# A graph-attention layer and a mixture of experts on one core: the order of a split, extra TensorE products, and two ring sizes

## The chip, the cores and the metric

## What is computed

The input is 64 graphs of 128 nodes with 128 features each, and an adjacency matrix for each graph. The reference does two residual steps:

```
x = x + gnn(layernorm(x), adj)      # per graph: Wh = h W; e = leaky_relu(s1[i] + s2[j]), masked by adj;
                                    # softmax over j; attention @ Wh
x = x + ffn(layernorm(x))           # per row: 8 expert logits, softmax, best two experts;
                                    # sum of weight * (gelu(x W1 + b1) W2 + b2), H = 256
```

## The kernel before, in words

Everything is float32. The work has two stages, one after the other, and each engine has its own queue, written out by hand; semaphores tie the queues together.

**The graph stage** goes over eight groups of eight graphs (`NG` = 8). For group g TensorE turns x (`turn_x`, L1219, two halves of four graphs, into the two banks of the PSUM tile `q_ps`), ScalarE copies each half to SBUF (`copy_xT`, L394), TensorE projects it (`project`, L1234) and ScalarE copies the result, scaled, to `wh` (`copy_wh`, L401). Two columns of it are s1 and s2. DVE splits them into a rounded part and a rest (`split_s`, L592), TensorE turns the split columns (L1255, into `q_ps`), ScalarE copies them as `s_rows` (`copy_s`, L420), and TensorE forms the scores of the group in `q_ps` (`score`, L1246: for each half two products that bring in the mask, L1261 and L1262, then one with `s_rows` as weights, L1263, and four with it as data, L1266). ScalarE copies the scores out, DVE does leaky ReLU and the negated row maximum (`softmax_shift`, L616, lines L607 and L612), ScalarE exp (`exp`, L433), TensorE turns the probabilities (L1275) and multiplies them with `wh` (L1283) in `attend` (L1270). DVE then divides, adds x and computes norms, the router and the class of each row (28 pairs of experts), TensorE counts ranks (`count_ranks`, L1288, in the first bank of `q_ps`), ScalarE copies the ranks out (`copy_rank`, L462), DVE turns them into a row's place, and POOL scatters the rows to HBM sorted by class (`sort_rows`, L336, eight scatters for a group).

These steps are staggered. In step i of DVE's loop (L1039) stand the rows of group i, `softmax_shift(i + 1)`, `split_s(i + 2)`, and the norms and routing. In step i of TensorE's loop (L1310) stand `score(i + 1)`, `attend(i)`, `count_ranks(i - 2)`, `turn_x(i + 3)` and `project(i + 3)`; the last three groups have no x to turn. ScalarE's loop (L496) starts with `copy_s(i + 1)` and then `exp(i)`. After the loop comes the last routing on DVE alone, the table of tiles (`turn_table`, L1319, and `copy_table`, L518) and the last count of ranks.

**The expert stage** goes over `NT` = 91 tiles of 128 sorted rows; each tile has one pair of experts. For tile n SP loads the rows into a ring of `XR` = 8 buffers (L281 to L288; from tile 8 on it waits until the store of eight tiles back has landed), ScalarE normalises them (`normalise`, L549, three tiles ahead), TensorE turns them (`turn`, L1336), ScalarE copies them (`copy_xnT`, L531), TensorE does the first layer (`up`, L1342) with weights that DVE has copied to a ring of `WR` = 3 pairs (`fetch_pair`, L837), ScalarE does gelu (`gelu`, L538), TensorE the second layer (`down`, L1358), DVE combines both experts' outputs with the rows (`combine`, L1162), and POOL scatters the result to the output (`store_tile`, L343). TensorE's queue has for each n: turn(n + 2), up(n + 1), down(n). DVE's loop (L1174) has for each n: fetch_pair(n + 2), a piece of the table for the tiles from 21 on (`late_1` to `late_12`, spread over the first eleven tiles), combine(n). POOL's loop (L380) puts one scatter of the last group's rows behind each of the first six stores.

Of the kernel before, what the change touches and what calls it, by code (L numbers as in the profile page):

```python
# [13 lines left out]
P = 128  # L14
GB = 8
# [15 lines left out]
XR = 8  # L31
WR = 3
NO_TOKEN = 1 << 20
# [8 lines left out]
def build(nc, x, adj, W, a, gate_w, gate_b, W1, b1, W2, b2, out, sorted_rows):  # L42
# [7 lines left out]
    with ExitStack() as ctx:  # L50
# [44 lines left out]
        pair_w = sb("pair_w", [P, WR, 2, W2C])  # L95
# [128 lines left out]
        OS = 2  # L224

# [160 lines left out]
        def _(act):  # L386
# [7 lines left out]
            def copy_xT(g, h):  # L394
                act.wait_ge(xT_done, 2 * g + h + 1)
# [24 lines left out]
            def copy_s(g):  # L420
                act.wait_ge(s_done, g + 1)
                if g >= 1:
                    act.wait_ge(scores_done, 2 * g)
                nc.scalar.activation(s_rows[:, :], q_ps[0:32, 0:P], ACT.Copy).then_inc(s_ready, 1)
# [71 lines left out]
            for i in range(NG):  # L496
# [14 lines left out]
                if i + 3 < NG:  # L511
                    copy_xT(i + 3, 0)
                    copy_xT(i + 3, 1)
# [24 lines left out]
            def gelu(n):  # L538
# [3 lines left out]
                for k in range(2):  # L542
                    for c in range(HC):
                        q = k * HC + c
                        last = nc.scalar.activation(hid[:, n % WR, q, :], wh_ps[:, n % WR, q * P:(q + 1) * P], ACT.Gelu,  # L545
                                                    bias=pair_w[:, n % WR, k, B1 + c:B1 + c + 1])
# [14 lines left out]
            for n in range(NT):  # L561
# [5 lines left out]
                if n == 11:  # L567
                    copy_table(1)

        @block.vector  # L570
        def _(dve):
# [265 lines left out]
            def fetch_pair(n):  # L837
                if n >= WR:
                    dve.wait_ge(hid_ready, n - WR + 1)
                for k in range(2):  # L840
                    e = nc.values_load(entry(n, 1 + k), engines=[mybir.EngineType.DVE], min_val=0, max_val=E - 1,
                                       skip_runtime_bounds_check_because=BOUNDED)
                    last = nc.vector.tensor_copy(pair_w[:, n % WR, k, :], experts[:, bass.ds(e, 1), 0:W2C])  # L843
# [195 lines left out]
            for i in range(NG):  # L1039
# [6 lines left out]
                else:  # L1046
                    rows_and_first(i)
                if i + 1 < NG:
                    softmax_shift(i + 1)
                if i + 2 < NG:  # L1050
                    split_s(i + 2)
# [40 lines left out]
            fetch_pair(1)  # L1092
            slots(NG - 1)
# [80 lines left out]
            for n in range(NT):  # L1174
                if n + 2 == NE:
                    dve.wait_ge(table_ready, 2)
                if n + 2 < NT:
                    fetch_pair(n + 2)
# [20 lines left out]
                combine(n)  # L1199

        @block.tensor
        def _(pe):
            def keep_busy(count):
                for _ in range(count):
                    nc.tensor.matmul(q_ps[:, 0:512], ones_bf[:, 0:P], ones_bf[:, :], start=True, stop=True)

# [12 lines left out]
            def turn_x(g):  # L1219
                pe.wait_ge(x_loaded[g % XB], 16 * (g // XB) + 16)  # L1220
                for h in range(2):
# [12 lines left out]
            def project(g):  # L1234
# [4 lines left out]
                for k in range(GB):  # L1239
                    if k % 4 == 0:  # L1240
                        pe.wait_ge(xT_ready, 2 * g + 1 + k // 4)
                    dst, o = bank(wh_ps, k)
                    last = nc.tensor.matmul(dst[:, o * WE:(o + 1) * WE], xT[:, k, :], w_ext[:, :], start=True, stop=True)  # L1243
                last.then_inc(wh_done, 1)

            def score(g):  # L1246
# [8 lines left out]
                nc.tensor.transpose(q_ps[0:32, 0:P], s_cols[:, :, :, :].bitcast(F32).rearrange("n h w g -> n (h w g)"),  # L1255
                                    ident[:, :]).then_inc(s_done, 1)
                pe.wait_ge(s_ready, g + 1)
# [157 lines left out]
```

## Time and profile before

| | before |
| --- | --- |
| runs shown | 411.97 us median of 3 (411.75 to 414.87) |
| profiled execution | 411.06 us, span 409.2 us |
| graph stage | to about 186 us of the span |
| expert stage | from about 186 us on |
| busy: TensorE, its weight loads, DVE, ScalarE, POOL | 79%, 71%, 59%, 61%, 44% of the span |
| chain that ended last | TensorE 65%, DVE 14%, ScalarE 5%, no known cause 4% |

The busy shares are averages over the two stages. In the rows below a time in brackets is how long the engine stood idle before the instruction, with what ended it; "issue" is idle time for which the profile shows no cause. PE is TensorE, PEld its weight load, ACT ScalarE, SPq the load queue of SyncE. The ends of TensorE's products are modelled, their starts are measured.

### The profile page before, as it was taken

To read this page: it belongs to the slowest core of one execution; us is meant where nothing else is said; L and a number is where in the kernel's file an instruction comes from. 1 tells how busy PE (TensorE), PEld (TensorE's weight loads), DVE (VectorE), ACT (ScalarE), POOL (GpSimd) and SP (SyncE) were. 2 spreads that over 40 slices of the span, in tenths; PEclk is the share of its full clock that TensorE was granted. 3 is DMA by queue.
4 is the path that set the end of the run, shared out by engine and by line. 5 is a ranking of instruction groups with operands and counts; after the bars stand their busy time and mean duration, and the time that the engine had idled before them with its cause. 6 is when DMAs were issued, how large, how long until landed. Compare 5 with 4: busy or idle time off the path is not lost.

```text
span 409.2 us, 9357 instructions
## 1 busy us (share of the span) xinstructions
PE 322.4 (79%) x2349; PEld 289.5 (71%) x2356; DVE 243.4 (59%) x1056; ACT 248.2 (61%) x796; POOL 178.2 (44%) x203
## 2 busy tenths in 40 slices
PE   7797979956865932327768999999999999999980
PEld 4576657744744721116767999989999999999970
DVE  4646496974828396662537566656655566566640
ACT  3665665734546340025637888788877787888840
POOL 5847000436060625763554444444444444444440
PEclk9968586888586668556999999999999999999995
DMA  7962030409410101122112121212212211122100
GB/s 205 302 172 81 22 104 7 125 32 213 76 53 1 53 13 42 47 75 54 47 59 61 55 67 52 55 50 66 69 55 64 59 52 50 51 53 62 37 2 0
DMA packets 42231, 28.07 MB, mean 69 GB/s; under 512 B 5188, under 2 KB 40030, under 8 KB 42182
## 3 DMA queue, kind: packets, MB, share of 16 engines
q1 hardware_dynamic: 37222, 18.69, 18.8%
q0 software_dynamic: 4960, 8.80, 6.9%
q8 instruction: 22, 0.36, 0.4%
q14 instruction: 27, 0.22, 0.2%
HBM read 16.78 MB, written 12.23 MB: 71 GB/s over the span
## 4 chain that ended last, share of the span: by engine, by line
PE 65%; DVE 14%; issue 5%; ACT 5%; another core or an unknown queue 4%; POOL 3%; DMA 1%; POOLq 0%; DVEq 0%; ACTq 0%
PE at_ps L1371 22%; PE wh_ps L1350 19%; PE at_ps L1283 3%; PE at_ps L1369 3%; PE q_ps L1275 3%; PE wh_ps L1243 3%; PE q_ps L1340 3%; DVE rows L634 2%; PE q_ps L1266 2%; DVE lrelu L607 2%; PE q_ps L1263 2%; PE q_ps L1261 1%; ACT hid L545 1%; PE q_ps L1231 1%
## 5 line engine op out<-in xcount | busy, mean ns | idle before, releaser
L345 POOL DMA_INDIRECT out_x<-o_sb,xt x91 | 89.5, 984 | 114.3 <-DVE o_sb L1170 107.2
L545 ACT ACTIVATE hid<-wh_ps,pair_w 128x128 f32<-128x128 f32 x364 | 103.6, 368 | 19.9 <-PE wh_ps L1350 19.3
L1371 PE MATMUL at_ps<-experts,hid 128*128 x728 | 111.1, 287 | 0.0
L1350 PE MATMUL wh_ps<-xnT,pair_w 128*128 128x128 f32 x728 | 98.9, 280 | 7.7 <-DVE pair_w L843 7.5
L338 POOL DMA_INDIRECT sorted_rows<-rows,pos x64 | 62.0, 969 | 95.6 <-DVE pos L835 78.1
L1371 PEld LDWEIGHTS at_ps<-experts,hid 128*128 128x128 f32 x728 | 95.9, 192 | 2.4
L1350 PEld LDWEIGHTS wh_ps<-xnT,pair_w 128*128 128x128 f32 x728 | 90.1, 195 | 8.7 <-DVE pair_w L843 8.2
L843 DVE COPY pair_w<-experts 128x258 f32 x182 | 54.6, 300 | 27.9 <-issue 18.9
L1167 DVE SCALAR_TENSOR_TENSOR o_sb<-at_ps,xt 128x128 f32<-128x128 f32 x91 | 31.9, 351 | 61.5 <-PE at_ps L1371 59.0
L554 ACT ACTIVATE xn<-xt 128x128 f32<-128x128 f32 x91 | 44.4, 489 | 11.9 <-DMA xt<-sorted_rows 6.8
L1369 PE MATMUL at_ps<-experts,ones_bf 65*128 x182 | 40.8, 224 | 3.7 <-ACT hid L545 3.0
L535 ACT ACTIVATE xnT<-q_ps 128x128 f32<-128x128 f32 x91 | 25.4, 279 | 16.4 <-PE q_ps L1340 10.4
L1170 DVE SCALAR_TENSOR_TENSOR o_sb<-at_ps,xt,o_sb 128x128 f32<-128x128 f32 x91 | 32.0, 351 | 3.2
L1283 PE MATMUL at_ps<-wh,probsT 128*128 128x139 f32 x128 | 27.6, 393 | 3.9 <-issue 3.3
L1283 PEld LDWEIGHTS at_ps<-wh,probsT 128*128 128x128 f32 x128 | 25.6, 288 | 6.3 <-issue 5.0
L626 DVE RECIPROCAL rowinv<-at_ps 128x3 f32<-128x3 f32 (+1 forms) x24 | 4.1, 172 | 39.9 <-PE at_ps L1283 37.3
L1340 PE MATMUL q_ps<-ident,xn 128*128 128x128 f32 x91 | 25.3, 280 | 1.8 <-ACT xn L554 1.8
L1243 PE MATMUL wh_ps<-w_ext,xT 128*128 128x146 f32 x128 | 22.2, 338 | 2.9 <-ACT xT L398 2.9
L1243 PEld LDWEIGHTS wh_ps<-w_ext,xT 128*128 128x128 f32 x128 | 20.6, 231 | 4.9 <-issue 3.3
L1275 PE MATMUL q_ps<-ident,probs 128*128 128x128 f32 x64 | 14.4, 382 | 11.6 <-ACT probs L439 7.9
L468 ACT ACTIVATE rank<-q_ps 128x252 f32<-128x252 f32 x8 | 3.0, 380 | 33.5 <-PE q_ps L1298 17.9
L1369 PEld LDWEIGHTS at_ps<-experts,ones_bf 65*128 65x128 bf16 x182 | 18.0, 99 | 5.5 <-issue 5.4
(198 smaller groups left out, 420.5 us busy)
## 6 DMA issues: line engine op xcount, KB each, us to landing
xt<-sorted_rows SPq DMA_DIRECT2D x91, 66.5 KB
xin<-in_x SPq DMA_DIRECT2D x8, 512.0 KB, 4.7
adj_sb<-in_adj SPq DMA_DIRECT2D x8, 512.0 KB
sorted_rows<-no_row SPq DMA_DIRECT2D x1, 1862.0 KB, 18.1
out_x<-o_sb,xt POOLq DMA_INDIRECT x91
experts<-in_L_ffn_W SPq DMA_DIRECT2D x1, 1024.0 KB, 8.7
experts<-in_L_ffn_W SPq DMA_DIRECT2D x2, 512.0 KB, 8.9
sorted_rows<-rows,pos POOLq DMA_INDIRECT x64
```

The source lines that it names most:

```text
L338: nc.gpsimd.indirect_dma_start(out=sorted_rows, out_offset=bass.IndirectOffsetOnAxis(ap=pos[:, t:t + 1], axis=0), in_=rows[:, t, :], in_of ...
L345: nc.gpsimd.indirect_dma_start(out=out_v, out_offset=bass.IndirectOffsetOnAxis(ap=xt[:, n % XR, TOK:TOK + 1].bitcast(I32), axis=0), in_=o_ ...
L545: last = nc.scalar.activation(hid[:, n % WR, q, :], wh_ps[:, n % WR, q * P:(q + 1) * P], ACT.Gelu, bias=pair_w[:, n % WR, k, B1 + c:B1 + c ...
L554: nc.scalar.activation(xn[:, n % 2, :], t[:, 0:P], ACT.Identity, bias=t[:, SHIFT:SHIFT + 1], scale=t[:, RSTD:RSTD + 1]).then_inc(xn_ready, 1)
L843: last = nc.vector.tensor_copy(pair_w[:, n % WR, k, :], experts[:, bass.ds(e, 1), 0:W2C])
L1170: nc.vector.scalar_tensor_tensor(out=o_sb[:, n % XR, :], in0=at_ps[:, n % 2, P:2 * P], scalar=t[:, CWB:CWB + 1], in1=o_sb[:, n % XR, :], o ...
L1243: last = nc.tensor.matmul(dst[:, o * WE:(o + 1) * WE], xT[:, k, :], w_ext[:, :], start=True, stop=True)
L1283: last = nc.tensor.matmul(dst[:, o * (WK + 1):(o + 1) * (WK + 1)], probsT[:, k, :], wh[:, g % WB, k, :], start=True, stop=True)
L1340: nc.tensor.transpose(q_ps[:, (n % 2) * 512:(n % 2) * 512 + P], xn[:, n % 2, :], ident[:, :]).then_inc(xnT_done, 1)
L1350: last = nc.tensor.matmul(wh_ps[:, n % WR, q * P:(q + 1) * P], pair_w[:, n % WR, k, c * P:(c + 1) * P], xnT[:, n % 2, :], start=True, stop ...
L1369: nc.tensor.matmul(at_ps[:, n % 2, cols], ones_bf[0:65, 0:P], b2_rows, start=True, stop=False)
L1371: last = nc.tensor.matmul(at_ps[:, n % 2, cols], hid[:, n % WR, k * HC + c, :], experts[:, bass.ds(e, 1), W2C + c * P:W2C + (c + 1) * P], ...
```

## The change

- `split_s(i + 2)` goes ahead of `softmax_shift(i + 1)` in DVE's loop. The turned s columns go to the second bank of `q_ps`; `score` issues the two mask products of the first half before it waits for `s_rows`.
- From group 3 on `turn_order` puts the second half of x first, in the turn, the copy and the projection.
- `keep_busy_later` issues products of 128x512 of ones whose result is not used: 6 before the scores of group 7, 12 before the attention of group 7, 16 before the last count of ranks.
- `XR` is 12 instead of 8.
- DVE's loop in the expert stage has combine(n) first, then the copy of pair n + 3, then the piece of the late table; three pairs are copied ahead of the loop, the ring of pairs has `PR` = 4 buffers, and the late table is turned and copied at tile 13 instead of 11.

```
-XR = 8
+XR = 12
 WR = 3
+PR = 4
...
+        def turn_order(g):
+            return (0, 1) if g < 3 else (1, 0)
...
-                nc.scalar.activation(s_rows[:, :], q_ps[0:32, 0:P], ACT.Copy).then_inc(s_ready, 1)
+                nc.scalar.activation(s_rows[:, :], q_ps[0:32, 512:512 + P], ACT.Copy).then_inc(s_ready, 1)
...
             def fetch_pair(n):
-                if n >= WR:
-                    dve.wait_ge(hid_ready, n - WR + 1)
+                if n >= PR:
+                    dve.wait_ge(hid_ready, n - PR + 1)
...
+                if i + 2 < NG:
+                    split_s(i + 2)
                 if i + 1 < NG:
                     softmax_shift(i + 1)
-                if i + 2 < NG:
-                    split_s(i + 2)
...
             fetch_pair(1)
+            fetch_pair(2)
             slots(NG - 1)
...
             for n in range(NT):
-                if n + 2 == NE:
+                combine(n)
+                if n + 3 == NE:
                     dve.wait_ge(table_ready, 2)
-                if n + 2 < NT:
-                    fetch_pair(n + 2)
+                if n + 3 < NT:
+                    fetch_pair(n + 3)
                 if n == 0:
                     late_1()
...
-                combine(n)
...
+            def keep_busy_later(count):
+                pe.wait_ge(wh_ready, NG)
+                for _ in range(count):
+                    nc.tensor.matmul(wh_ps[:, 0, :], ones_bf[:, 0:P], ones_bf[:, :], start=True, stop=True)
...
-                for h in range(2):
+                for h in turn_order(g):
...
-                pe.wait_ge(s_ready, g + 1)
                 pe.wait_ge(mask_ready, g + 1)
                 for h in range(2):
                     cols = slice(h * 512, (h + 1) * 512)
                     nc.tensor.matmul(q_ps[:, cols], mask_rows[:, :], ones_bf[0:32, :], start=True, stop=False)
                     nc.tensor.matmul(q_ps[:, cols], mask_diag[:, :], mask[:, g % 2, cols], start=False, stop=False)
+                    if h == 0:
+                        pe.wait_ge(s_ready, g + 1)
...
             for i in range(NG):
+                if i + 3 == NG + 1:
+                    keep_busy_later(6)
                 if i + 1 < NG:
                     score(i + 1)
+                if i + 3 == NG + 2:
+                    keep_busy_later(12)
                 attend(i)
...
             turn_table(0)
+            keep_busy_later(16)
             count_ranks(NG - 1)
...
-                if n == 11:
+                if n == 13:
                     turn_table(1)
```

## Rows read from the trace of the kernel before

**Rows 1.** Chain of waits, whole span: start us, length us, what.

```profile
154.93 6.92 another core or an unknown queue
...
224.12 0.89 PE wh_ps L1350 x8
...
262.24 0.89 PE wh_ps L1350 x8
...
394.00 0.89 PE wh_ps L1350 x8
```

**Rows 2.** Timeline, groups 0 and 1: start us, length us, engine, line, operation, [idle before].

```profile
40.84 0.40 PE L1255 MATMUL q_ps<-ident,s_cols 128*32 128x128 f32 x1 [2.29 <-DVE s_cols L599]
...
41.59 0.60 PE L1261 MATMUL q_ps<-ones_bf,mask_rows 32*128 32x512 bf16 x1 [0.36 <-ACT s_rows L424]
...
54.20 1.28 DVE L607 SCALAR_TENSOR_TENSOR lrelu<-scores 128x512 f32<-128x512 f32 x2
...
57.03 0.28 PE L1255 MATMUL q_ps<-ident,s_cols 128*32 128x128 f32 x1 [1.80 <-DVE s_cols L599]
```

**Rows 3.** Timeline, groups 2 and 3.

```profile
69.98 1.07 PE L1231 MATMUL q_ps<-ident,xin 128*128 128x128 f32 x8 [0.56 <-ACT rank L468]
...
73.45 0.27 PE L1255 MATMUL q_ps<-ident,s_cols 128*32 128x128 f32 x1
...
76.99 1.46 PE L1275 MATMUL q_ps<-ident,probs 128*128 128x128 f32 x8
...
87.66 1.24 PE L1231 MATMUL q_ps<-ident,xin 128*128 128x128 f32 x8 [4.50 <-ACT rank L468]
```

**Rows 4.** Timeline, group 5.

```profile
127.67 1.14 ACT L391 ACTIVATE mask<-adj_sb,half_col 128x1024 bf16<-128x1024 int32 x1
128.06 1.28 DVE L607 SCALAR_TENSOR_TENSOR lrelu<-scores 128x512 f32<-128x512 f32 x2
...
130.89 0.39 PE L1255 MATMUL q_ps<-ident,s_cols 128*32 128x128 f32 x1 [3.68 <-DVE s_cols L599]
...
131.49 2.43 ACT L439 ACTIVATE probs<-lrelu,less_max 128x128 f32<-128x128 f32 x8
...
136.64 1.97 PE L1275 MATMUL q_ps<-ident,probs 128*128 128x128 f32 x8
```

**Rows 5.** Waits, whole span: who waits for whom, us in total, times, longest.

```profile
PE q_ps L1275 <- ACT probs L439: 7.9, 1, 7.9
PE wh_ps L1350 <- DVE pair_w L843: 7.5, 3, 2.8
...
ACT xn L554 <- DMA xt<-sorted_rows: 6.8, 9, 1.4
```

**Rows 6.** Waits of SP's own queue, same columns.

```profile
SPq L287 <- DMA out_x<-o_sb,xt: 35.6, 30, 3.0
```

**Rows 7.** Stretches: us, busy by engine, TensorE's granted clock, DMA share, GB/s.

```profile
125.97:129.38 3.41, 1.24 (x12) 0.83 (x10) 3.41 (x17) 2.13 (x7) 0.00 (x0) 1.00 0.00 0
129.38:139.60 10.22, 7.89 (x27) 5.60 (x29) 6.61 (x41) 5.29 (x15) 5.65 (x6) 0.50 0.10 33
...
153.30:160.10 6.80, 2.60 (x24) 2.17 (x22) 5.33 (x33) 0.42 (x2) 5.27 (x6) 1.00 0.19 55
```

**Rows 8.** Groups of instructions by line: count | busy us, mean ns | idle before.

```profile
L338 POOL DMA_INDIRECT sorted_rows<-rows,pos x64 | 62.0, 969 | 95.6 <-DVE pos L835 78.1 <-issue 17.1 <-DVE o_sb L1170 0.3
L843 DVE COPY pair_w<-experts 128x258 f32 x182 | 54.6, 300 | 27.9 <-issue 18.9
```

**Rows 9.** Timeline of TensorE, end of the graph stage.

```profile
155.23 0.67 PE L1298 MATMUL q_ps<-rank,ident 128*128 128x252 f32 x2
...
170.66 1.44 PE L1326 MATMUL wh_ps<-ident,tile_cols 128*1 128x128 f32 x6
181.57 0.39 PE L1294 MATMUL q_ps<-chosen,earlier 128*128 128x252 bf16 x1 [9.47 <-DVE small L808]
...
182.64 1.19 PE L1298 MATMUL q_ps<-rank,ident 128*128 128x252 f32 x2
```

**Rows 10.** Timeline of TensorE near the start: products of 128x512 of ones.

```profile
11.34 1.03 PE L1205 MATMUL q_ps<-ones_bf 128*128 128x512 bf16 x4
```

More of the change, by code:

```diff
@@ L94, in build @@
         experts = sb("experts", [P, E, WCOLS])
-        pair_w = sb("pair_w", [P, WR, 2, W2C])
+        pair_w = sb("pair_w", [P, PR, 2, W2C])
         xin = sb("xin", [P, XB, GB, P])
@@ L394, in copy_xT @@
             def copy_xT(g, h):
-                act.wait_ge(xT_done, 2 * g + h + 1)
+                act.wait_ge(xT_done, 2 * g + 1 + turn_order(g).index(h))
                 if g >= 1:
@@ L511, in _ @@
                 if i + 3 < NG:
+                    copy_xT(i + 3, 1)
                     copy_xT(i + 3, 0)
-                    copy_xT(i + 3, 1)
                 if i >= 1:
@@ L545, in gelu @@
                         last = nc.scalar.activation(hid[:, n % WR, q, :], wh_ps[:, n % WR, q * P:(q + 1) * P], ACT.Gelu,
-                                                    bias=pair_w[:, n % WR, k, B1 + c:B1 + c + 1])
+                                                    bias=pair_w[:, n % PR, k, B1 + c:B1 + c + 1])
                 last.then_inc(hid_ready, 1)
@@ L842, in fetch_pair @@
                                        skip_runtime_bounds_check_because=BOUNDED)
-                    last = nc.vector.tensor_copy(pair_w[:, n % WR, k, :], experts[:, bass.ds(e, 1), 0:W2C])
+                    last = nc.vector.tensor_copy(pair_w[:, n % PR, k, :], experts[:, bass.ds(e, 1), 0:W2C])
                 last.then_inc(pair_ready, 1)
@@ L1238, in project @@
                     pe.wait_ge(setup_act, 3)
[L1239 to L1243, printed above, removed]
+                for h in turn_order(g):
+                    pe.wait_ge(xT_ready, 2 * g + 1 + turn_order(g).index(h))
+                    for k in range(4 * h, 4 * h + 4):
+                        dst, o = bank(wh_ps, k)
+                        last = nc.tensor.matmul(dst[:, o * WE:(o + 1) * WE], xT[:, k, :], w_ext[:, :], start=True, stop=True)
                 last.then_inc(wh_done, 1)
@@ L1254, in score @@
                     pe.wait_ge(rank_ready, g - 3)
-                nc.tensor.transpose(q_ps[0:32, 0:P], s_cols[:, :, :, :].bitcast(F32).rearrange("n h w g -> n (h w g)"),
+                nc.tensor.transpose(q_ps[0:32, 512:512 + P], s_cols[:, :, :, :].bitcast(F32).rearrange("n h w g -> n (h w g)"),
                                     ident[:, :]).then_inc(s_done, 1)
-                pe.wait_ge(s_ready, g + 1)
                 pe.wait_ge(mask_ready, g + 1)
@@ L1349, in up @@
                         q = k * HC + c
-                        last = nc.tensor.matmul(wh_ps[:, n % WR, q * P:(q + 1) * P], pair_w[:, n % WR, k, c * P:(c + 1) * P],
+                        last = nc.tensor.matmul(wh_ps[:, n % WR, q * P:(q + 1) * P], pair_w[:, n % PR, k, c * P:(c + 1) * P],
                                                 xnT[:, n % 2, :], start=True, stop=True)
@@ L1381, in _ @@
             for n in range(NT):
-                if n == 11:
+                if n == 13:
                     turn_table(1)
```

## The prediction

> **What bounds the kernel now.** I read the chain of waits first, since it says which engine's work ends last in each stretch. It falls in two. From 224 us on it is TensorE alone, one tile after another, at a pitch of (262.24 - 224.12) / 18 = 2.118 us [rows 1]; nothing can be won there but gaps. Tile 12 starts at 224.12 and tile 90 at 394.00: 169.88 us for 78 pitches of 2.118 = 165.2, so 4.7 us are gaps. Before 186 us the chain goes back and forth between DVE, ScalarE and TensorE, group by group, and has pieces that the profile puts down to nothing it knows, the longest 6.92 us at 154.93 [rows 1]. So I then read the timeline of single groups. In groups 0 and 1 TensorE stands idle for 2.29 and 1.80 us ahead of the turn of the split s columns and names DVE's split as what it waited for; the split stands behind leaky ReLU and row maximum on DVE, which began at 54.20 for a turn at 57.03 [rows 2]. After the turn it idles another 0.36 us until ScalarE has copied s. From group 2 on the split is no longer the last thing: the turn follows at once on the projection (no idle time is shown at 73.45), and TensorE idles earlier, 0.56 us before turning x, until ScalarE has copied the ranks out of the same bank (at 87.66 it is 4.50 us) [rows 3]. In group 5 there is no x left to turn and the split is last again: 3.68 us idle before 130.89 [rows 4]. Last I read the lists of waits for the expert stage: ScalarE waits 6.8 us in 9 places for rows to land, SP's load queue waits 30 times for a store to land, which frees a buffer of the ring, and TensorE waits three times, 7.5 us in all, for first layers that DVE has not copied yet [rows 5, 6].
>
> **Split first.** Nothing is added; two small DVE instructions move ahead of four large ones. In groups 0 and 1 the turn can start when the projection ends, which is 2.29 and 1.80 us earlier. The products of the mask no longer wait for the copied s, which hides the 0.36 us [rows 2]. Together 2.65 + 2.16 = 4.8 us. What is late next is exp: ScalarE's copy of s stood ahead of exp in its queue and is now early, while leaky ReLU and maximum start some 0.4 us later, behind the split. That is hidden so long as exp ends before the scores do; where the scores become faster than exp, exp is the floor. DVE's split now waits for ScalarE's copy of the projection with all of the softmax queued behind it; in these groups that copy is done before DVE arrives, and I price the wait at nothing; if the cover failed, the whole DVE chain would slip by the same time.
>
> In group 5 the mask is finished at 127.67 + 1.14 = 128.81. The score's first product now starts 0.75 us after the turn at 130.89 (the step from 40.84 to 41.59 [rows 2]), so at 131.64; it can start at 128.85, 2.8 us earlier. The floor is exp: it can begin near 130.3 instead of 131.49 and takes 2.43, so the second half of the probabilities can be turned at about 132.7, while now it is turned 0.98 after 136.64, at 137.6 [rows 4]. The gain is capped at 4.9 us.
>
> **Idle products.** Four take 1.03 us at full clock [rows 10]; at half the clock I take double. Six cost 1.55 to 3.1, twelve 3.1 to 6.2, sixteen 4.1 to 8.2 us. The six stand behind group 3's ranks and must be over by 128.5, when the new split is ready; the clock was at full speed until 129.38 and at half from there [rows 7], so they start near 127.2 at full clock and end near 128.75, beside the mask: cost nothing, at half clock up to 1.6 us. The twelve stand in a wait of 7.9 us for exp [rows 5]: nothing. What they buy: the scores of group 5 take 136.64 - 130.89 = 5.75 us at half clock, those of group 2 took 76.99 - 73.45 = 3.54 at full [rows 3, 4]; 2.2 us, which the cap cuts to 2.1. Ends 0 and 2.1; I take 2.1, since the six end where the scores begin. The sixteen follow the turned table, whose products end near 172.1, and end between 176.2 and 180.3, ahead of the last count of ranks at 181.57, so they delay nothing. That count takes 2.26 us now; its last two products take 1.19 against 0.67 at full clock [rows 9], so full clock would save 2.26 x (1 - 0.67 / 1.19) = 1.0, and about as much again in the first tile's first layer. Ends 0 and 2.0; I take 1.0, since the gap to be bridged, 1.3 to 5.4 us, lies on both sides of one that the clock outlasted: TensorE's work before ended at 155.90 and full clock was granted up to 160.1 [rows 7, 9].
>
> **Halves turned.** From group 3 the second half of x is turned first, into the bank that the ranks don't use. That takes 0.56 us of idle time from groups 2, 3 and 4, and the mask's early start 0.36: 0.92 each. I count it whole in group 2 and by half in 3 and 4, where signals come late and the copy of x stands behind that of the ranks on ScalarE: 1.8 us, ends 0.9 and 2.8.
>
> **Ring of 12.** A load waits for the store of twelve tiles back, four pitches (8.5 us) more room; SP's queue has nothing else in it. The eight late tiles of the expert stage make up the 4.7 us, and ScalarE's waits for landing rows are about as long [rows 1, 5, 6]. Ends 0 and 4.7; I take 4.7. Four more loads are issued at once at the stage's start.
>
> **DVE's order.** I follow the queue: before it is copy 2, combine 0, copy 3, combine 1; after it is combine 0, copy 3, combine 1, copy 4, with copy 2 put ahead of the loop. Copy n+3 stands between combine n and combine n+1 in both. Only copy 2 (two of 0.30 us [rows 8], ahead of the last slots) and the steps of the late table move, the latter one tile later, and so does its turn on TensorE and its copy on ScalarE. The fourth buffer takes away a wait that combine n has already made good. Nothing on the path: 0, ends -1 and +1. The 7.5 us of waiting for first layers [rows 5] therefore stay.
>
> **Sum.** 4.8 + 2.8 + 2.1 + 1.0 + 1.8 + 4.7 = 17.2 us off the profiled execution's 411.06, which is 393.9. The median of the runs shown is 411.97, 0.9 above, so I predict 394.8, rounded to 395.
>
> **Rivals.** (a) Late signals set the pace: with the scatters of sorted rows on POOL (64, 969 ns each, in bursts of eight [rows 8]) signals of all engines arrive late; 4.50 us at 87.66 and 6.92 at 154.93 [rows 1, 3] lie in such bursts. If those set the time of groups 3 to 5 and of the tail, the 4.9 of group 5, the 1.0 of the tail and 0.9 of groups 3 and 4 are lost: 401.6. For it: the size of these pieces; against it: group 5's wait of 3.68 us lies outside a burst. (b) The idle products don't hold the clock: 3.1 lost, 397.9. The Trainium skill, "TensorE: Matmul & The Clock Gate", section "The HAM clock gate", calls half speed the default that activity lifts; by that the sixteen are worth nothing if the wait behind them is long, and the forecast would be 1.0 more. The trace agrees that idle stretches end at half clock. (c) The ring doesn't help, because a late landing comes from the DMA engines and not from the wait: 4.7 lost, 399.5. (d) The title is right about DVE and my reading of the queue wrong: the three waits go too, 395 - 7.5, near 387. (e) Slower: the loads issued together delay the pairs of store and scatter on POOL at the start of the expert stage, and with them the signals on which DVE's copies hang. Three of the first twelve tiles now pay 7.5 / 3 = 2.5 us each; the gain of 17.2 is eaten when seven more do, and all nine others paying gives 395 + 22.5 = 417. Against it: SP issues them one by one. The Trainium skill, "DMA: Bandwidth & Descriptors", section "SWDGE vs HWDGE vs iDMA", says that a DMA engine takes turns between the queues of both kinds, which speaks for (e); no run here shows it yet. (f) Several of these together leave no change.
>
> **How the numbers follow.** Forecast 0.36, (a) 0.25, (b) 0.11, (c) 0.06, (d) 0.06, (e) 0.08, (f) 0.08. A change under 1% (4.1 us) is about what can't be told from none. Faster than 407.9 are the forecast and (a) to (d): 0.84; same 0.08; slower 0.08. The range runs from (d), 387, to 405: (a) with group 2's and the forecast's low bounds (0.9 and 2.5 of the ring) on top. The forecast's own range is 391 to 400.
>
> **What would show it.** Right: no wait of TensorE for the split in groups 0, 1 and 5; score products ahead of the copied s; at most one late tile after tile 12; full clock in group 5's scores. The three waits for first layers should remain; if they are gone, DVE's order was read wrongly. If groups 3 and 4 keep their length and pieces of unknown cause grow, (a) holds. The forecast is wrong if the expert stage starts later than about 176 us, or if tiles 0 to 12 take over 5 us longer than now.

## The result, and the profile after

The changed kernel takes 397.94 us (median of 10 runs, 396.75 to 401.27); in the same session the kernel before takes 411.19 us (median of 10). The ratio is 0.9688, with a 95% interval of 0.9651 to 0.9725: 13 us faster, and 3 us above the 395 us of the forecast. The profiled execution took 397.28 us, span 395.5 us.

The time lies inside the stated range, but 13.2 us came off and not the 17.2 of the sum, and most of its terms did not come out. To see that I cut the graph stage at the first reciprocal of each group's row sums on DVE ("stretch g" runs from that of group g to that of group g + 1; stretch 7 ends with the first layer of tile 0) and the expert stage at the first layers of tiles 0, 14 and 90. All of these are starts in the timelines. What the prediction calls the scores of group 5 are those formed in stretch 5, the program's `score(7)`.

| stretch | before | after | change | forecast |
| --- | --- | --- | --- | --- |
| 0, 1 | 16.22, 16.08 | 13.10, 12.79 | -3.1, -3.3 | -2.65, -2.16 |
| 2 | 13.83 | 14.03 | +0.2 | -0.9 |
| 3 | 22.64 | 22.73 | +0.1 | -0.46 |
| 4 | 20.88 | 12.05 | **-8.8** | -0.46 |
| 5 | 18.76 | 18.14 | **-0.6** | **-4.9** |
| 6 | 12.11 | 15.30 | **+3.2** | 0 |
| 7 (tail) | 31.98 | 32.66 | +0.7 | -1.0 |
| tiles 0 to 14 | 41.66 | 42.82 | +1.2 | 0 |
| tiles 14 to 90 | 165.65 | 162.76 | -2.9 | -4.7 (from tile 12) |

The timeline of TensorE in stretches 0 and 1 (start us, length us, engine, line, operation, idle before in brackets) answers to [rows 2]:

```profile
38.12 0.27 PE L1265 MATMUL q_ps<-ident,s_cols 128*32 128x128 f32 x1
38.32 0.38 PE L1270 MATMUL q_ps<-ones_bf,mask_rows 32*128 32x512 bf16 x1
...
43.44 1.76 PE L1286 MATMUL q_ps<-ident,probs 128*128 128x128 f32 x8 [2.22 <-ACT scores L434]
...
51.48 0.27 PE L1265 MATMUL q_ps<-ident,s_cols 128*32 128x128 f32 x1
...
56.18 1.11 PE L1286 MATMUL q_ps<-ident,probs 128*128 128x128 f32 x8 [1.60 <-ACT scores L434]
```

The waits for the split (2.29 and 1.80 us) are gone, and the first mask product starts 0.20 us after the turn instead of 0.75. It also takes 0.38 us instead of 0.60: the scores ran at half clock before and run at full clock now. What TensorE waits for next is ScalarE's copy of the scores, and that copy stands behind exp in ScalarE's queue and starts as exp ends:

```profile
40.37 2.44 ACT L443 ACTIVATE probs<-lrelu,less_max 128x128 f32<-128x128 f32 x8 [1.68 <-DVE less_max L616]
42.72 1.05 ACT L434 ACTIVATE scores<-q_ps 128x512 f32<-128x512 f32 x2
```

The timeline around the six idle products and the scores of stretch 5 answers to [rows 4]:

```profile
109.67 0.67 PE L1309 MATMUL q_ps<-rank,ident 128*128 128x252 f32 x2
111.40 1.47 PE L1215 MATMUL wh_ps<-ones_bf 128*128 128x512 bf16 x5 [1.06 <-ACT x_gate L420]
117.27 0.40 PE L1265 MATMUL q_ps<-ident,s_cols 128*32 128x128 f32 x1 [4.40 <-DVE s_cols L603]
...
122.96 1.97 PE L1286 MATMUL q_ps<-ident,probs 128*128 128x128 f32 x8
```

The split is late again, 4.40 us of it, although it now stands first. DVE and ScalarE in the same microseconds, and POOL beside them, show why:

```profile
111.93 0.18 DVE L630 RECIPROCAL rowinv<-at_ps 128x3 f32<-128x3 f32 x1 [1.68 <-remote]
115.51 0.17 DVE L630 RECIPROCAL rowinv<-at_ps 128x2 f32<-128x2 f32 x1 [2.14 <-remote]
116.35 0.38 ACT L472 ACTIVATE rank<-q_ps 128x252 f32<-128x252 f32 x1 [5.00 <-remote]
```

```profile
104.75 0.96 POOL L342 DMA_INDIRECT sorted_rows<-rows,pos  x1 [10.03 <-DVE pos L839]
106.01 0.96 POOL L342 DMA_INDIRECT sorted_rows<-rows,pos  x1 [0.30 <-issue]
...
113.58 0.96 POOL L342 DMA_INDIRECT sorted_rows<-rows,pos  x1 [0.30 <-issue]
```

The count of ranks for which ScalarE waits at 116.35 ended on TensorE at 109.67 + 0.67 = 110.34. Its signal came 6 us later, when POOL's eight scatters, at a pitch of 1.26 us, were over. The profile calls such a releaser "remote". In the program this copy waits for TensorE and DVE, and not for POOL. The Trainium skill, "Perfetto Trace Analysis", section "Summary: the profiler window per engine type", says that the propagation of a semaphore lies outside the window that the profile gives an instruction; the trace agrees, since nothing on TensorE shows these 6 us.

An earlier split alone would not have helped here. In ScalarE's queue the mask of the last group stands behind the late copy of the ranks, and the first product of the scores waited for that mask:

```profile
116.77 1.14 ACT L395 ACTIVATE mask<-adj_sb,half_col 128x1024 bf16<-128x1024 int32 x1
117.96 0.60 PE L1270 MATMUL q_ps<-ones_bf,mask_rows 32*128 32x512 bf16 x1 [0.30 <-ACT mask L395]
```

The list of waits over the whole span (who waits for whom, us in total, times, longest) answers to [rows 5, 6]:

```profile
ACT rank L472 <- remote: 22.9, 4, 6.9
DVE rowinv L630 <- remote: 7.1, 3, 3.3
```

Before, the ranks waited 15.5 us in this way in three places, now 22.9 us in four. These four copies start 1.56, 1.81, 1.81 and 1.70 us after the last scatter of a burst ended (at 80.78, 116.35, 132.81 and 149.31): these signals were held up until a burst was over. In the page's chain, pieces of no known cause grew from 4% to 6% of the span:

```profile
PE 60%; DVE 17%; another core or an unknown queue 6%; ACT 5%; issue 4%; POOL 3%; DMA 1%; POOLq 0%; DVEq 0%; ACTq 0%
```

In the expert stage the costliest groups (line, count, busy us, mean ns, idle before) show that the landing rows are no longer waited for, while TensorE still waits now and then for a first layer that DVE has not copied:

```profile
L1366 PE MATMUL wh_ps<-xnT,pair_w 128*128 128x128 f32 x728 | 99.9, 282 | 3.3 <-DVE pair_w L847 1.8
...
L558 ACT ACTIVATE xn<-xt 128x128 f32<-128x128 f32 x91 | 44.0, 485 | 0.1
```

### The profile page after: what moved, and what is told of

It is laid out like the page before. It is cut to its first block, busy times and chain, and to the rows that moved or that the text cites. A ratio compares the mean times of both kernels' runs of the same rounds, so it can differ in the third digit from the quotient of the medians.

```text
span 395.5 us, 9416 instructions
## 1 busy us (share of the span) xinstructions
PE 322.3 (81%) x2381; PEld 290.2 (73%) x2390; DVE 243.3 (62%) x1056; ACT 248.4 (63%) x796; POOL 178.2 (45%) x203
## 4 chain that ended last, share of the span: by engine, by line
PE 60%; DVE 17%; another core or an unknown queue 6%; ACT 5%; issue 4%; POOL 3%; DMA 1%; POOLq 0%; DVEq 0%; ACTq 0%
PE at_ps L1387 23%; PE wh_ps L1366 22%; PE q_ps L1356 3%; PE at_ps L1385 3%; DVE rows L638 3%; PE at_ps L1294 2%; PE q_ps L1286 2%; DVE bn L658 2%; PE wh_ps L1253 2%; ACT probs L443 2%; DVE less_max L616 1%; ACT wh L417 1%; DVE lrelu L611 1%; DMA xin<-in_x 1%
## 5 line engine op out<-in xcount | busy, mean ns | idle before, releaser
L549 ACT ACTIVATE hid<-wh_ps,pair_w 128x128 f32<-128x128 f32 x364 | 103.8, 369 | 30.2 <-PE wh_ps L1366 27.6
L1387 PE MATMUL at_ps<-experts,hid 128*128 x728 | 112.9, 291 | 0.0
L1366 PE MATMUL wh_ps<-xnT,pair_w 128*128 128x128 f32 x728 | 99.9, 282 | 3.3 <-DVE pair_w L847 1.8
L1387 PEld LDWEIGHTS at_ps<-experts,hid 128*128 128x128 f32 x728 | 97.6, 195 | 2.4
L1366 PEld LDWEIGHTS wh_ps<-xnT,pair_w 128*128 128x128 f32 x728 | 91.4, 197 | 4.6 <-DVE pair_w L847 2.0
L472 ACT ACTIVATE rank<-q_ps 128x252 f32<-128x252 f32 x8 | 3.1, 389 | 38.2 <-remote 22.9
L443 ACT ACTIVATE probs<-lrelu,less_max 128x128 f32<-128x128 f32 x64 | 19.5, 387 | 6.6 <-DVE less_max L616 6.6
L1253 PE MATMUL wh_ps<-w_ext,xT 128*128 128x146 f32 x128 | 20.8, 323 | 2.4 <-ACT xT L402 2.4
L1253 PEld LDWEIGHTS wh_ps<-w_ext,xT 128*128 128x128 f32 x128 | 19.5, 220 | 3.9 <-issue 2.2
L638 DVE SCALAR_TENSOR_TENSOR rows<-at_ps,rowinv,xin 128x128 f32<-128x128 f32 x64 | 21.6, 346 | 0.1
```

The lines of the kernel that those rows point to most:

```text
L638: last = nc.vector.scalar_tensor_tensor(out=rows[:, g * GB + k, 0:P], in0=src[:, o * (WK + 1):o * (WK + 1) + P], scalar=rowinv[:, k:k + 1] ...
L1366: last = nc.tensor.matmul(wh_ps[:, n % WR, q * P:(q + 1) * P], pair_w[:, n % PR, k, c * P:(c + 1) * P], xnT[:, n % 2, :], start=True, stop ...
L1387: last = nc.tensor.matmul(at_ps[:, n % 2, cols], hid[:, n % WR, k * HC + c, :], experts[:, bass.ds(e, 1), W2C + c * P:W2C + (c + 1) * P], ...
```

## The experiments

Each kernel was compared with the kernel before in its own session. Those of one session ran on one chip; the kernel before has a median of 411.31 us in the session of the first four, 405.38 in that of the next four, 406.50 in the fifth (the run with spaced scatters and the one after it) and 407.44 in the last, so ratios, and times within a session, are what can be compared. The stretches of the kernel before come from its one profile, the one that the prediction read.

### Parts taken out of the changed kernel

**Without the idle products.** The three calls are left out:

```
-                if i + 3 == NG + 1:
-                    keep_busy_later(6)
...
-                if i + 3 == NG + 2:
-                    keep_busy_later(12)
...
-            keep_busy_later(16)
```

> The changed kernel (397.9 us median) without its 34 idle products on TensorE; all else unchanged. The prediction's step: they hold the clock for group 5's scores (2.1 us) and for the last count of ranks (1.0 us), so 397.9 + 3.1 = 401.0. Rival, read from the trace after the change (group 7's scores from 117.27 on and the last count of ranks at 169.63 both ran at half clock in spite of the products ahead of them): they buy nothing and delay nothing, 397 to 399. The trace should then show both places at half clock as well.

Measured: 398.83 us, ratio 0.9705 (0.9642 to 0.9768). That is not told apart from the changed kernel's 0.9688; the 3.1 us of the forecast would be a ratio of about 0.976, which the interval just holds, so the trace has to decide. The windows of the scores, of the last group's attention and of the last count of ranks (us, length, busy time of TensorE, its weight loads, DVE, ScalarE, POOL, then TensorE's granted clock, DMA share, GB/s), first with the idle products:

```profile
117.27:122.96 5.69, 5.39 (x15) 3.04 (x15) 5.69 (x27) 3.71 (x11) 1.46 (x2) 0.50 0.03 12
...
137.62:139.90 2.28, 2.23 (x9) 1.83 (x10) 2.28 (x17) 1.71 (x5) 1.83 (x2) 0.50 0.09 30
...
169.63:171.90 2.27, 2.26 (x11) 1.45 (x11) 1.43 (x5) 0.00 (x0) 1.74 (x2) 0.50 0.38 91
```

and without them:

```profile
118.72:124.05 5.33, 4.86 (x15) 3.04 (x16) 5.33 (x23) 3.46 (x11) 1.09 (x2) 0.50 0.00 0
139.03:141.31 2.28, 2.23 (x9) 1.82 (x10) 2.28 (x17) 1.72 (x5) 1.83 (x2) 0.50 0.09 30
169.78:172.04 2.26, 2.26 (x11) 1.45 (x11) 1.34 (x4) 0.00 (x0) 1.74 (x2) 0.50 0.36 97
```

The same three places run at half clock either way: all 34 products buy nothing in this kernel.

**Ring of 8.** `XR = 8` in the changed kernel.

> The changed kernel with the ring of xt and o_sb buffers set back from 12 to 8. The prediction's step: a load waits for a store four pitches earlier again and the late tiles come back, 4.7 us: 402.6. Reading of the two traces: from tile 14 to tile 90 the gaps shrank from 4.7 to 1.8 us, so 2.9 us come back: 400.8. Rival: the landings are late for another reason and the ring is worth nothing: 398. In the trace ScalarE's waits for landing rows (11.9 us before, 0.1 after) come back in the first two cases and stay away in the last.

Measured: 400.03 us, ratio 0.9768 (0.9709 to 0.9827), 2 us above the changed kernel, though the intervals overlap. The waits for landing rows are back in the list (before the change they were 6.8 us; the 11.9 us named above are all idle time ahead of that instruction, whatever ended it):

```profile
ACT xn L558 <- DMA xt<-sorted_rows: 6.6, 11, 1.0
```

Tiles 14 to 90 take 164.59 us, 1.8 more than with the ring of 12. The ring's mechanism is as forecast, its size about half.

**DVE's expert loop as before.** Copies for tile n + 2 stand ahead of combine(n), with three buffers and the late table turned at tile 11:

```
-PR = 4
+PR = 3
...
-                combine(n)
-                if n + 3 == NE:
+                if n + 2 == NE:
...
-                if n + 3 < NT:
-                    fetch_pair(n + 3)
+                if n + 2 < NT:
+                    fetch_pair(n + 2)
...
+                combine(n)
```

> The changed kernel with DVE's expert loop as it was before: copies of first layers for tile n+2 ahead of combining tile n, three buffers, the late table turned at tile 11. The prediction's step: the queue's order is the same, so 397.9 with ends of -1 and +1. Rival (d): the order is what shortened the waits for first layers (7.5 us before, 1.8 after), so 5.7 us come back: 403.6.

Measured: 398.27 us, ratio 0.9698 (0.9646 to 0.9751): nothing, as forecast. TensorE's wait for first layers is 2.6 us in one place with the old loop and 1.8 in one with the new. So the order was not what shortened the 7.5 us of before. These waits change from kernel to kernel: with the new loop they are 6.0 us in three places with the ring of 8, and 0.6 us in two in the last run below, in which no late signal is listed. In this run's profile tiles 0 to 14 take 45.69 us, 2.9 more than in the changed kernel; the times don't show that.

**Halves in the old order.**

```
-            return (0, 1) if g < 3 else (1, 0)
+            return (0, 1)
...
-                    copy_xT(i + 3, 1)
                     copy_xT(i + 3, 0)
+                    copy_xT(i + 3, 1)
```

> The changed kernel with the halves of x turned in their old order in every group. The prediction's step: 0.92 us in group 2 and half of it in groups 3 and 4 come back, 1.8 us: 399.7, ends 398.8 and 400.7. Rival, read from the trace after the change (group 2 took 14.03 us against 13.83 before, and in group 3 the other half still waited 5.13 us for the copied ranks): the order only moves the wait from one half to the other, so 397.9 within 0.7.

Measured: 400.07 us, ratio 0.9771 (0.9710 to 0.9832); again the intervals overlap. The time is near the 399.7 us of the prediction's step, but not for its reason. The trace says where a difference can lie: stretch 2 takes 14.01 us (14.03 with the halves turned), so the 0.92 us that were forecast there don't exist; stretches 4 and 5 together take 33.2 instead of 30.2 us. In this run stretch 4 is the long one (19.9) and stretch 5 the short one (13.3), the other way round than in the changed kernel. That is not the 0.5 us of a shorter wait; a stretch that meets a burst of scatters at another moment fits it.

### Single parts put into the kernel before

**The split alone.** The two calls in DVE's loop change places, nothing else.

```
-                if i + 1 < NG:
-                    softmax_shift(i + 1)
                 if i + 2 < NG:
                     split_s(i + 2)
+                if i + 1 < NG:
+                    softmax_shift(i + 1)
```

> The kernel before (411.2 us median) with DVE's split of the s columns put ahead of leaky ReLU and row maximum, and nothing else of the change; the first product still waits for the copied s. The prediction's step, less the early mask (2 x 0.36): 2.29 + 1.80 in groups 0 and 1 and 2.8 in group 5, 6.9 us, so 404.3. Rival, read from the two traces (groups 4 and 5 traded time with the bursts of scatters): groups 0 and 1 get 4.1 us shorter as forecast, and what becomes of them depends on where the later groups meet the bursts, so 404 to 409 with group 5 not shorter by 2.8.

Measured: 400.83 us, ratio 0.9862 (0.9829 to 0.9895), that is 4 to 7 us off, and the 6.9 us lie at the end of the interval. But in stretch 5 TensorE still waits for the split, longer than the 3.68 us of [rows 4]:

```profile
118.96 0.40 PE L1255 MATMUL q_ps<-ident,s_cols 128*32 128x128 f32 x1 [6.30 <-DVE s_cols L599]
```

The gain came in stretches 0 and 1 (2.3 and 3.1 us) and in stretches 4 and 5 by 4.8 and 2.7, where the bursts lie elsewhere than before, while stretch 6 became 3.1 us and tiles 14 to 90 became 2.3 us longer, beside more waits for rows with the ring of 8 (ScalarE waits 17.0 us for landing rows in 16 places, before 6.8 in 9).

**The ring alone.** `XR = 12` in the kernel before.

> The kernel before with a ring of 12 and nothing else of the change. The prediction's step: 4.7 us from the late tiles, 406.5. Reading of the two traces: from tile 14 on 2.9 us, and nothing in the first tiles, 408.3. Rival: landings are late for another reason, 411.

Measured: 403.17 us, ratio 0.9938 (0.9913 to 0.9964), 1.5 to 3.5 us off. The 4.7 us of the forecast lie outside. In the trace tiles 14 to 90 take 161.76 instead of 165.65 us, 0.8 above 76 pitches of 2.118, so a ring of 12 can make that whole stretch nearly free of gaps; in the times less arrives.

### What makes the signals late

The long stretches 3, 5 and 6 of the changed kernel hold most of the remote waits, and bursts of eight scatters lie in each. Two kernels ask whether that is the cause: in the first the bursts are taken away from the graph stage.

```
-            for g in range(NG - 1):
-                pool.wait_ge(place_step, PL * (g + 1))
-                sort_rows(g * GB, (g + 1) * GB)
...
             pool.wait_ge(place_step, PL * NG)
-            sort_rows(last, last + 2)
+            sort_rows(0, last + 2)
```

> The changed kernel with all scatters of sorted rows (POOL) put off until the last group's places are known, so that no scatter runs beside groups 1 to 7; the computation is the same, and the expert stage, which has to wait for 58 scatters in a row, starts some 70 us later and is not read. Only the graph stage counts. If signals that come late during bursts of scatters set the pace of groups 3, 5 and 6, these take 12 to 15 us each instead of 22.7, 18.1 and 15.3, and the row sums of group 7 begin near 128 instead of 141.9. If the lengths come from TensorE's and DVE's own work, they stay within 1 us of what they were and group 7's row sums begin near 142.

Measured, in a single execution (452.23 us in all): stretches 2 to 6 take 13.8, 13.9, 13.3, 12.9 and 11.8 us, and group 7's row sums begin at 125.54 instead of 141.92. The list of waits has no remote one up to that point. The late signals cost the graph stage 16.4 us. What remains is close to DVE's own work, the third busy time in stretches 3 to 6 together, 48.69 of 51.89 us:

```profile
73.65:125.54 51.89, 43.70 (x255) 34.29 (x254) 48.69 (x280) 34.22 (x102) 0.00 (x0) 0.84 0.26 48
```

**Spaced scatters.** In the second the scatters stay where they are, with a small fill of a scratch area on POOL between them:

```
+                    if t < last - 1:
+                        pool.wait_ge(filler_step, len(fillers))
+                        nc.gpsimd.memset(selector_raw[:, 0:4, :], 0.0).then_inc(filler_step, 1)
+                        fillers.append(t)
```

> The changed kernel with one small fill of a scratch area on POOL (about 0.45 us) between the scatters of a burst, so that they stand at a pitch of about 1.75 us instead of 1.26; nothing else. With no scatter beside them (the run with the scatters put off) groups 3, 5 and 6 took 13.9, 12.9 and 11.8 us instead of 22.7, 18.1 and 15.3. If it is the back-to-back issue that makes signals late, half or more of these 17 us go: group 7's row sums begin near 132 and the run takes 387 to 391. If any scatter makes signals late, the bursts now last 13 us instead of 9 and the lateness is longer: 398 to 405.

Measured: **377.30 us, ratio 0.9280 (0.9239 to 0.9320)**, less than either reading gave. One of the six executions took 1654 us; no profile shows it, and its cause is open (the two later kernels with the same kind of fill had no such execution in six each). POOL's timeline in a burst:

```profile
98.05 0.97 POOL L345 DMA_INDIRECT sorted_rows<-rows,pos  x1 [0.17 <-issue]
99.02 0.54 POOL L351 MEMSET selector_raw<- 32x512 f32 x1
99.73 0.97 POOL L345 DMA_INDIRECT sorted_rows<-rows,pos  x1 [0.17 <-issue]
```

With a pitch of 1.68 us instead of 1.26, stretches 2 to 6 take 13.9, 14.0, 13.2, 13.0 and 12.3 us, as long as with no scatter at all, although POOL is now busy almost without a break. Signals are late not because scatters run, but because they are issued back to back. And here the six idle products stand where they were meant to:

```profile
103.44 1.46 PE L1222 MATMUL wh_ps<-ones_bf 128*128 128x512 bf16 x6
105.03 0.28 PE L1272 MATMUL q_ps<-ident,s_cols 128*32 128x128 f32 x1
```

The split is in time, the six end where the scores begin, and the scores' window has a granted clock of 0.90 instead of 0.50. Whether the six hold it is not shown, as no run spaces the scatters without them. The last count of ranks, 3.83 us of idle time behind the sixteen, still runs at 0.50.

### The same in the first tiles

In the changed kernel tiles 0 to 14 take 42.82 us, 13 above 14 pitches of 2.118 = 29.65. Beside them POOL issues pairs of a store and a scatter, back to back within a pair (183.95 and 185.25, 186.71 and 188.01, and so on).

**The last scatters apart.** Scatters behind every third store:

```
-                if last + 2 + n < N_GRAPHS:
-                    sort_rows(last + 2 + n, last + 3 + n)
+                if n % 3 == 0 and last + 2 + n // 3 < N_GRAPHS:
+                    sort_rows(last + 2 + n // 3, last + 3 + n // 3)
```

> The changed kernel with the last group's remaining six scatters behind every third store (tiles 0, 3, 6, 9, 12, 15) instead of behind each of the first six, so that POOL no longer issues twelve of them back to back. If the late signals of the first tiles come from this burst, tiles 0 to 14 take 33 to 37 us instead of 42.8 (29.7 without any gap) and the run 389 to 393. If they come from the start of the stage itself (first loads, the late table's steps on DVE), tiles 0 to 14 stay near 42.8 and the run near 398; slower than that if the load of tile 21, which waits for the last scatter, is now late.

Measured: 399.94 us, ratio 0.9844 (0.9804 to 0.9884). Tiles 0 to 14 fall to 37.91 us, between the two readings (a store, a scatter and a store still stand 1.3 us apart), and all of it is lost behind them: the load of tile 21 waits for the last scatter and the rows behind it land late, which ScalarE's timeline shows:

```profile
228.49 0.49 ACT L558 ACTIVATE xn<-xt 128x128 f32<-128x128 f32 x1 [6.27 <-DMA xt<-sorted_rows]
```

**All of the last scatters first.**

```
-            sort_rows(last, last + 2)
+            sort_rows(last, N_GRAPHS)
```

and no scatter behind a store.

> The changed kernel with all eight scatters of the last group ahead of the first store (in POOL's idle stretch from 177 to 184 us) instead of two there and one behind each of the first six stores. If the back-to-back pairs of store and scatter cost the first tiles their 13 us, most of it goes: late signals remain until about 185, and tiles 0 to 14 take 34 to 38 us instead of 42.8, the run 391 to 395. If the late signals simply follow the scatters to where TensorE starts the stage, the first layer of tile 0 or tile 1 starts 5 us or more later and the run is at 396 to 399, no change.

Measured: 395.84 us, ratio 0.9742 (0.9700 to 0.9785). The gain in the tiles did not come, they take 44.15 us. The second reading is the nearer one: the stall followed the scatters to the start of the stage, only a tile later than named and larger. Between the first layers of tiles 1 and 2 lie 13.99 us, in which ScalarE waits for a finished product of TensorE (first layer of tile 0, over at 174.44 us, read from 184.73 on; the burst ended at 182.36):

```profile
ACT hid L547 <- remote: 11.3, 1, 11.3
```

From tile 3 to tile 11 there is no gap. So wherever the back-to-back issues lie, what runs beside them is late.

**Fills behind the stores too.** Two lengths of fill, behind every scatter and behind each of the first stores. First about half as long (32x256, 333 ns, first 20 stores):

> The changed kernel with a fill half as long as in the run with spaced scatters (about 0.3 us, a pitch of about 1.4 us) behind every scatter, and behind each of the first 20 stores as well. In that run (377.3 us) POOL itself had become the bound: its 48th scatter ended at 148.4 and the first layer of tile 0 began at 154.96, while the early table was copied at 140.4. If a pitch of 1.4 us is enough to keep signals in time, the graph stage keeps its 125.9 us up to group 7's row sums, the expert stage begins 5 to 8 us earlier, tiles 0 to 14 take 32 to 37 us instead of 43.2, and the run takes 359 to 366. If it is too short, late signals return in groups 3, 5 and 6 and the run takes 375 to 395.

Measured: 377.99 us, ratio 0.9288 (0.9246 to 0.9330). At a pitch of 1.45 us late signals are fewer but not gone: stretches 3 and 4 take 15.4 and 16.8 us (5 and 6, also named, stay at 13.2 and 12.4), and tiles 0 to 14 take 43.36. The fill and its wait are the same but for the length, so it is the length that counts. The one late copy of ranks on ScalarE up to group 7's row sums, with this pitch (in stretch 4), and then the first of three with 1.26 (the changed kernel, in stretch 3):

```profile
94.44 0.38 ACT L483 ACTIVATE rank<-q_ps 128x252 f32<-128x252 f32 x1 [3.43 <-remote]
```

```profile
80.78 0.38 ACT L472 ACTIVATE rank<-q_ps 128x252 f32<-128x252 f32 x1 [4.19 <-remote]
```

Then the longer fill (32x512, 554 ns) behind every scatter and the first 28 stores:

> The same with the fill of the run with spaced scatters (0.54 us, a pitch of 1.7 us), behind every scatter and behind each of the first 28 stores. The graph stage as there, or up to 3 us longer on POOL, as six more fills stand ahead of the 48th scatter. If back-to-back pairs of store and scatter are what delays signals in the first tiles, tiles 0 to 14 take 32 to 37 us instead of 43.2 and the run 367 to 372; if not, they stay near 43 and the run takes 377 to 381.

Measured: **370.69 us (370.42 to 371.40), ratio 0.9116 (0.9078 to 0.9155)**, the fastest of all. Tiles 0 to 14 take 32.01 us, and no wait in the whole span has a remote releaser. The page's chain has no piece of unknown cause any more; POOL stands in its place:

```profile
PE 55%; POOL 16%; DVE 15%; issue 5%; ACT 3%; DMA 2%; SPq 0%; POOLq 0%; DVEq 0%; ACTq 0%
```

Now POOL's queue is what the expert stage waits for. In the chain of waits (start us, length us, what) scatters and fills follow each other up to the 48th scatter, the last that the first load needs, at 150.32; its landing and the load of the rows lead straight to the first layer:

```profile
148.63 0.97 POOL sorted_rows L350
...
149.60 0.55 POOL selector_raw L345
...
150.32 2.39 DMA sorted_rows<-rows,pos
...
154.88 2.31 DMA xt<-sorted_rows
...
157.22 0.50 ACT xn L569
...
158.24 1.83 PE wh_ps L1377 x8
```

What a fill between 333 and 554 ns would give, or fills in the bursts that meet the long waits only, was not tried; nor were fills in the kernel before.

## Why the prediction was near in its sum and wrong in most parts

**Split first, stretches 0 and 1: right.** 6.4 us against 4.8 in this pair of profiles. The wait and the copied s went as worked out, and exp is the floor, as was said: the copy of the scores that TensorE waits for stands behind it. That 4.8 was too small is not shown. Group 2's row sums begin between 59.47 and 59.96 us in every profile with the split first; with the old order they begin at 66.33 in the kernel before and at 64.45 in the run with the ring alone, so the gain is about 4.8 to 6.7 us. In the profile of before a mask product took 0.60 us [rows 2] and takes 0.38 after, and the window of the scores of stretch 0 has a granted clock of 0.50 before and 1.00 after. That the wait cost the full clock is not shown either: with the ring alone a wait of 3.48 us (to 39.77) was followed by a mask product of 0.38 us.

**Group 5: wrong.** 4.9 us were forecast, 0.6 came. The failing step is "it can start at 128.85": the start was taken from DVE's queue order, while DVE itself waited, and ScalarE too, for signals that come late beside POOL's scatters. In the profile of before the wait of 3.68 us, up to 130.89, lay between two bursts (111.90 to 121.69 and 132.43 to 142.23), which I used as an argument against rival (a) ("lies outside a burst"); the second of them lies in stretch 5 as well, up to its end. Making the groups ahead 6.4 us shorter moved that: after the change the burst of 104.75 to 114.54 lies across the row sums of stretch 5. The 8.8 us of stretch 4 fit the same shift: before, a whole burst lay in it, and after, none lies between 94.72 and 104.75. The step read one place of the bursts as if it were fixed. What the order is worth in stretch 5 with signals in time is open, as no run has the old order and spaced scatters.

**Idle products: wrong, 3.1 us forecast, none seen.** Rival (b) held for this term, by its condition: the six ended at 112.9, 4.40 us ahead of the scores, and the scores ran at 0.50. The Trainium skill, "TensorE: Matmul & The Clock Gate", section "The HAM clock gate", calls half speed the default; the trace agrees, with 0.50 behind both gaps. The argument that the clock would outlast a gap of 1.3 to 5.4 us was the weak step; the sixteen ended 6.44 us ahead of the count. With signals in time (spaced scatters) the six did end where the scores begin, at a clock of 0.90, so for the six the step that failed was when the split is ready. For the sixteen it was the clock: 3.83 us of idle time lay behind them there, and 0.50 behind that, although the prediction had read full clock for 4.2 us (155.90 to 160.1) behind TensorE's work.

**Halves turned: wrong.** 0.92 us in stretch 2 turned out as +0.2. The wait of 0.56 us [rows 3] was TensorE's, and TensorE does not bound that stretch. A window over stretch 2 of the kernel before shows it, and I had not asked for it:

```profile
66.33:80.16 13.83, 12.17 (x75) 9.97 (x76) 13.53 (x76) 9.18 (x27) 3.84 (x4) 0.87 0.30 92
```

The third busy time is DVE's: 13.53 of 13.83 us. Where signals are in time a group takes 12 to 14 us, little more than DVE's instructions. In stretch 3 of the changed kernel DVE is busy for 13.79 of 22.72 us:

```profile
73.71:96.43 22.72, 14.21 (x76) 12.19 (x77) 13.79 (x77) 11.70 (x38) 11.95 (x13) 0.80 0.61 119
```

The other 9 us are about what the late signals cost there: the stretch takes 13.9 us once the scatters are put off.

**Ring of 12: right in mechanism, too large.** 2.9 us in the profiles of before and after, 1.8 when it is taken out, 3.9 when it alone is put in, and 1.5 to 3.5 in the times of that run, against 4.7. Of the 1.8 us of gaps that are left behind tile 14, 1.5 are one gap at tile 54: ScalarE waits 2.19 us there for a remote releaser, up to 303.29, behind two stores 1.29 us apart (298.86 and 300.15). Before, the same two stores stand 1.30 us apart at 311.62 and 312.92, beside a gap of 0.7 us at tile 53 that I counted as a late landing. What brings these two stores together is open.

**DVE's order: 0 was right, its corollary wrong.** The three waits for first layers did not stay: one of 1.8 us is left of 7.5. No time came of it, since other waits took their place (tiles 0 to 14 take 42.82 us against 41.66). So rival (d) got its sign in the profile and not its 7.5 us, and the sign tells nothing of the order: with the same new loop and the ring of 8 there are three such waits, 6.0 us in all.

**Rivals (a) and (e).** Rival (a) named the mechanism that governs this kernel, at 401.6 us, and priced only the gains that it would eat. That it also gives gains (stretch 4) was not seen, nor that it costs the kernel 16.4 us in the graph stage and some 11 in the first tiles, 42.82 - 32.01. Rival (e) had the place right, POOL's pairs of store and scatter, and the wrong trigger: the pairs delay signals before and after the change alike, and tiles 0 to 14 became only 1.2 us longer. Of the signs named for (a), pieces of no known cause did grow, from 4% to 6%, and stretch 3 kept its length, but stretch 4 did not. The other tests set ahead of time read: no wait for the split in stretches 0 and 1, yes; in 5, no; score products ahead of the copied s, yes; full clock in stretch 5, no; at most one late tile, yes (tile 54; the longer pitch of tile 13, 3.01 us, is the turn of the late table, which stood at tile 11 before); expert stage from 174.58 us, under 176, yes. The total came near because what stretch 4 gave, and no step had forecast, made up for what stretches 5 and 6 and the tail did not. That is luck: without the 8.4 us that stretch 4 gave beyond its 0.46, by these profiles some 5 of the 13 us would be left. It is chance, too, that rival (b) was priced at 397.9.

## What to carry to other kernels

Before pricing a wait, ask for the busy time of every engine in that stretch: in stretch 2 DVE was busy for 98% of it, and a wait of TensorE there was worth nothing. Waits that the profile puts down to a remote or unknown releaser on a single core were signals that came late here; lay such waits beside POOL's queue, and if they follow bursts of indirect DMAs, try spacing the issues: here 0.5 us of filler between them, on top of the change, was worth more than all five parts of it together. A step that gains by moving work in time must be checked against what it then runs beside.

## What the runs showed of the hardware

- Signals of TensorE arrived up to 6 us late (110.34 to 116.35) in the changed kernel, while POOL issued eight indirect DMAs at a pitch of 1.26 us, and 10.3 us late (174.44 to 184.73) in the run with all of the last scatters first. With a fill between the issues, at a pitch of 1.45 us, ScalarE still waited 3.43 us for one, up to 94.44; at 1.68 us no such wait is left in the graph stage.
- The signals of the engines were not held up alike. In the burst from 104.75 on, a copy of ScalarE that ended at 111.34 released TensorE at 111.40, while TensorE's count of 110.34 reached ScalarE only at 116.35. A signal of DVE to itself was 1.15 us late (79.60 to 80.75) at the end of the first burst. The ends of TensorE's products are modelled, but its next products had started at 111.40.
- Pairs of a scatter and a store to the output, 1.3 us apart, went with late signals too; a burst of stores alone is in no run. Which path signals and these issues share is not shown by any run; neither was a single large indirect DMA tried.
- Putting off 56 scatters and spacing them give the same graph stage within 0.4 us (group 7's row sums at 125.54 and 125.87), so the scatters' traffic itself costs it nothing that can be seen.
- The kernel before has a median of 405.4 to 411.3 us in different sessions, 1.4% apart, so times of different sessions don't compare without their ratio.
